# Adding the normalised x on VectorE instead of TensorE, one-pass masks, halved one-hots and four output row buffers

## The chip, the cores and the metric

The kernel runs on one core of a Trainium2 chip. The metric is the device time of one execution in microseconds (us). TensorE does the matrix products, VectorE and ScalarE work on elements, GpSimd issues some of the transfers here, SyncE issues most of the others.

## What is computed

The reference is one layer: an adjacency with an own threshold for each row, applied to normalised x, and then a mixture of experts with rounded weights.

```python
x = x + _L0_xattn_ref(ctx_512, _layernorm(x), Wq, Wk, gamma_raw)
x = x + _L0_ffn_ref(_layernorm(x), router_w, gate_w, up_w, down_w)

def _L0_xattn_ref(h, adj_raw, Wq, Wk, gamma_raw):
    sim = einsum('bhnd,bhmd->bnm', Q, K) / (sqrt(d) * H)
    threshold = top_k(sim, int(n * 0.3))[0][:, :, -1:]
    A = sigmoid(sim) * (sim >= threshold)
    A = (A + swapaxes(A, -1, -2)) * 0.5
    gamma = sigmoid(gamma_raw)
    return (1.0 - gamma) * adj_raw + gamma * A

def _L0_ffn_ref(...):      # 8 experts, 2 for each token
    top_w, top_i = top_k(softmax(x @ router_w.T), 2)
    out += combine[:, e:e+1] * down(up(x_q) * square(relu(gate(x_q))))
```

x has 4 samples of 512 rows by 512 columns. In the first formula `adj_raw` is the normalised x. The weights are rounded to -1, 0 or 1 with a scale per matrix (a mean of magnitudes), activations to whole numbers of up to 127 with a scale per row.

## The kernel before

The 2048 rows of x are 16 tiles of 128 rows, 4 tiles (`RT`) to a sample. x stays in SBUF as `x_all`, the similarities as `sim`. Each engine runs a list of instructions written out by hand; semaphores join them. There are 24 weight matrices of 128x4096 values. A matrix is loaded by SyncE into one of four stages, its magnitudes are summed by ScalarE (`magnitude`, L731), TensorE adds the sums over the partitions (`weight_sums`, L526), VectorE makes the scale (`weight_scales`, L932), ScalarE or VectorE rounds (`rounded`), VectorE clips (`clip`, L948), and for 18 of them GpSimd stores the result to DRAM (L484). A stage can be loaded again once `rounded` has read it.

**Search.** VectorE looks for each row's threshold in four rounds of `count` (L1000), each with 16 counting passes (L1018). Between them stand the roundings and clips of three matrices. ScalarE has one `rounded` and three `magnitude` per round (L757).

**Samples.** For each sample b:

- VectorE: `thresholds(b)` (L1087) masks what lies above the found value, adds `sim`, and takes the eight largest; `adjacency(b)` (L1110) keeps the sigmoids at or above the threshold. Then it rounds a matrix, takes statistics (`x1_stats`) and maxima and minima (`x1_ends`) of the x1 tiles of sample b-1, clips two matrices, and makes `row_scales(b + 1)`: diagonal matrices `diag` of the coefficients `a1`.
- TensorE: `x_term` (L560) multiplies `diag` by the x tile, into a PSUM bank; `adjacency_term(b)` (L570) adds sig and its transpose to the same bank. For each x1 tile come four `transposes` (L581) and the `logits` (L592). Before sample b's first `x_term` stands `weight_sums`.
- ScalarE: `sigmoids(b)`, then `x1_rows(b - 1)` (L781): it reads each bank with the bias `b1` into `x_all` (`x1_out`), copies the transposed tiles (`copy_x1T`), and issues the store of the sample's x1 to the output. Then one `rounded` and two `magnitude`.

**Tail.** After the last sample VectorE computes the routing: the coefficients of the second normalisation, the two experts of each token, the ranks (with TensorE, L624 and L628), a running sum `ends` of the experts' tiles over eight values (L1205 to L1211), the place of each (token, expert) pair, and one-hot matrices (L1236 to L1239), which TensorE multiplies (L633) to get the list of tokens per tile. `rows_made(b)` (L1193) finishes the rounded rows of a sample, which SyncE stores to `token_rows`. GpSimd gathers from there (L493) once all are stored and `tile_tokens` is written.

**Expert loop.** There are 39 tiles of up to 128 tokens of one expert: transposes, gate and up products (L667), square and product, quantisation, transposes, down product (L687). ScalarE scales the result into one of two buffers `y_sb` (`scale_y`, L838), and GpSimd adds it to the output in DRAM (`add`, L497), each add after the one before has landed. `scale_y(i)` waits until the add of tile i-2 has landed (L842).

Of the kernel before, what the change touches and what calls it, by code (L numbers as in the profile page):

```python
# [17 lines left out]
ACT = mybir.ActivationFunctionType  # L18
AX = mybir.AxisListType
P = 128  # L20
# [33 lines left out]
def build(nc, x, ctxT, wqT, wkT, gamma, routerT, gateT, upT, downT, out):  # L54
# [22 lines left out]
    PAIRED = TT * TOPK  # L77
    MATS = 3
# [7 lines left out]
    EXPERTS_IN = 4  # L86
    ARENA = 13392
    SIM_SCALE = 1.0 / (float((D // 4) ** 0.5) * 4)
# [10 lines left out]
    with ctx:  # L99
# [113 lines left out]
        diag = [v.rearrange("p (t n) -> p t n", t=RT) for v in k_sb]  # L213
# [23 lines left out]
        y_sb = [carve(H) for _ in range(2)]  # L237
# [30 lines left out]
        s_diag = sem("row_scales_ready")  # L268
        s_diag_used = sem("row_scales_used")
# [18 lines left out]
        s_hot = sem("one_hots_made")  # L288
        s_places = sem("tokens_placed")
# [162 lines left out]
        def _(pool):  # L452
# [44 lines left out]
            def add(i):  # L497
                if i:
                    pool.wait_ge(s_added, 16 * i)
                pool.wait_ge(s_y_copied, 2 + i + 1)  # L500
                pool.indirect_dma_start(  # L501
                    sums[:, :], bass.IndirectOffsetOnAxis(ap=tile_tokens[:, i:i + 1], axis=0),
                    y_sb[i % 2], None, compute_op=ALU.add).then_inc(s_added, 16)

            SOONER = 6
            for i in range(SOONER):
                gather(i)
            for b in range(B):
                pool.wait_ge(s_x1_stored[b], 16)
# [7 lines left out]
        def _(pe):  # L517
# [42 lines left out]
            def x_term(b, t):  # L560

                pe.wait_ge(s_diag, b + 1)
                if b:
                    pe.wait_ge(s_x1, RT * (b - 1) + t + 1)
                last = nc.tensor.matmul(bank[2 + t][:, :], diag[b % 2][:, t, :], x_all[:, b * RT + t, :],  # L565
                                        start=True, stop=False)
                if t == RT - 1:
                    last.then_inc(s_diag_used, 1)

            def adjacency_term(b):  # L570

                pe.wait_ge(s_adj, RT * b + RT)
                for i in range(RT):
                    into = bank[2 + i]
                    nc.tensor.matmul(into[:, :], g_ident[:, :], sig[:, i, :], start=False, stop=False)
# [25 lines left out]
            for t in range(RT):  # L601
                x_term(0, t)
            adjacency_term(0)
            for b in range(1, B):
                weight_sums(group(13 + 2 * b))
                for t in range(RT):
                    x_term(b, t)
# [3 lines left out]
                logits(RT * b - 1)  # L611
                adjacency_term(b)
# [18 lines left out]
            pe.wait_ge(s_hot, 1)  # L631
            for n in range(PAIRED):
                last = nc.tensor.matmul(bank[2][:, 0:2 * TILES], place_hot[:, :, n],  # L633
# [84 lines left out]
        def _(act):  # L718
# [37 lines left out]

            for j in range(COUNTS):  # L757
                rounded(PER_ROUND * j)
                for n in range(PER_ROUND * j + 2, PER_ROUND * j + 5):
                    magnitude(n)  # L760

            def sigmoids(b):

                for t in range(RT):
                    nc.scalar.activation(sig[:, t, :], sim[:, RT * b + t, :], ACT.Sigmoid).then_inc(s_sig, 1)

            def x1_out(i):

                act.wait_ge(s_x1p, i + 1)
                nc.scalar.activation(x_all[:, i, :], bank[2 + i % RT][:, :], ACT.Identity,  # L770
                                     bias=b1[:, i:i + 1]).then_inc(s_x1, 1)
# [9 lines left out]
            def x1_rows(b):  # L781

                first = RT * b
                x1_out(first)
                for t in range(1, RT):
                    x1_out(first + t)
                    copy_x1T(first + t - 1)
# [3 lines left out]
                copy_x1T(first + RT - 1)  # L791
# [8 lines left out]
            for b in range(1, B):  # L800
                act.wait_ge(s_x1p, RT * b)
                sigmoids(b)
                x1_rows(b - 1)
# [4 lines left out]
            nc.scalar.activation(g_rest_exp[:, :], g_sig[:, :], ACT.Exp)  # L808
            x1_rows(B - 1)
# [28 lines left out]
            def scale_y(i, par):  # L838
                act.wait_ge(s_y, 1 + i + 1)
                act.wait_ge(s_osc, i + 1)  # L840
                if not (isinstance(i, int) and i < 2):
                    act.wait_ge(s_added, 16 * i - 16)  # L842
                act.wait_ge(s_gamma, 1)
                nc.scalar.activation(y_sb[par], bank[6 + par][:, :], ACT.Copy, scale=osc[par]).then_inc(s_y_copied, 1)  # L844
# [28 lines left out]
        def _(dve):  # L873
# [109 lines left out]
            chain.note(V.tensor_scalar(b1[:, :], nw[:, 0, 0, :], g_rest[:, :], -1.0, ALU.mult, ALU.mult))  # L983
# [78 lines left out]
            def x1_stats(b, ends=False):  # L1062

                for i in range(RT * b, RT * b + RT):
                    dve.wait_ge(s_x1, i + 1)
                    chain.note(V.bn_stats(st[:, 0, i, :], x_all[:, i, :]))
                    if ends:
                        chain.note(V.tensor_reduce(x1_max[:, i:i + 1], x_all[:, i, :], AX.X, ALU.max))
                        chain.note(V.tensor_reduce(x1_min[:, i:i + 1], x_all[:, i, :], AX.X, ALU.min))

            def x1_ends(b):

                tiles = slice(RT * b, RT * b + RT)
                chain.note(V.tensor_reduce(x1_max[:, tiles], x_all[:, tiles, :], AX.X, ALU.max))
                chain.note(V.tensor_reduce(x1_min[:, tiles], x_all[:, tiles, :], AX.X, ALU.min))

            def row_scales(b):

                if b >= 2:
                    dve.wait_ge(s_diag_used, b - 1)  # L1080
                for t in range(RT):
# [312 lines left out]
```

## Time and profile before

| | us |
|---|---|
| median of 3 runs | 530.75 |
| all runs | 531.23, 523.3, 530.75 |
| the profiled execution, its own time | 524.02 |
| its span | 522.3 |

| engine | busy us | share |
|---|---|---|
| TensorE (PE) | 346.1 | 66% |
| VectorE (DVE) | 441.4 | 85% |
| ScalarE (ACT) | 355.1 | 68% |
| GpSimd (POOL) | 133.9 | 26% |

The mean granted clock of TensorE is 0.826 of full speed. The span is cut at about 134 us (the search ends), 230 us (the last sample's statistics end) and 268 us (the first expert product). In the timeline a row is one instruction or several of a kind; where neighbours overlap, the distance between starts says more than the duration. In brackets stands the idle time of the engine before the row, and what ended it.

### The profile page before, as it was taken

What the parts mean: (1) busy time and instruction counts of PE and PEld (TensorE: products, weight loads), DVE (VectorE), ACT (ScalarE), POOL (GpSimd) and SP (SyncE); (2) the same over time, 40 slices, a digit from 0 to 9 for tenths busy, and PEclk for the clock granted to TensorE, in tenths of its full rate; (3) what the DMA queues carried; (4) which work ended last, traced back from release to release, by engine and by line L of the source; (5) the groups of instructions that cost most, each with busy time, mean ns of one, the idle gap of its engine ahead of it and who ended that gap; (6) DMA issues with size and microseconds to landing.
All of it is one profiled execution on the core that took longest, in us unless ns stands there. A gap on an engine that the chain in (4) does not pass through costs nothing.

```text
span 522.3 us, 7802 instructions
## 1 busy us (share of the span) xinstructions
PE 346.1 (66%) x1940; PEld 193.5 (37%) x1940; DVE 441.4 (85%) x1045; ACT 355.1 (68%) x424; POOL 133.9 (26%) x118
## 2 busy tenths in 40 slices
PE   5920000000288696961358999999999999999970
PEld 2410000000155464751324555444544555555430
DVE  5889997989799999988898888888878888888850
ACT  3689295655785958758646777767767777777740
POOL 6000100000010000000061434445444554554231
PEclk9975555555598888985559999999999999999995
DMA  6999999999949978350419966757765545444323
GB/s 188 379 429 345 380 376 402 408 408 407 398 168 424 418 285 334 105 219 1 164 45 387 337 151 175 163 116 205 212 169 121 85 69 83 70 65 76 44 41 40
DMA packets 24661, 116.10 MB, mean 222 GB/s; under 512 B 2929, under 2 KB 5233, under 8 KB 17713
## 3 DMA queue, kind: packets, MB, share of 16 engines
q1 hardware_dynamic: 12288, 76.74, 38.9%
q0 software_dynamic: 10224, 34.71, 26.9%
q10 hardware_dynamic: 2112, 4.19, 2.2%
q8 instruction: 20, 0.33, 0.3%
q14 instruction: 17, 0.13, 0.1%
HBM read 79.81 MB, written 35.83 MB: 221 GB/s over the span
## 4 chain that ended last, share of the span: by engine, by line
PE 35%; DVE 23%; issue 14%; DMA 13%; ACT 8%; POOL 4%; DVEq 0%; POOLq 0%; SPq 0%; ACTq 0%
PE bank L667 16%; PE bank L687 8%; DMA rounded_weights<-w_out 6%; DVE arena L1018 5%; ACT w_junk L731 3%; DMA arena<-x_in 3%; PE bank L565 3%; DVE w_out L945 3%; POOL arena L493 3%; DVE w_out L951 2%; DMA out<-arena,tile_tokens 2%; PE bank L677 2%; POOL out L501 1%; PE bank L588 1%; PE bank L596 1%
## 5 line engine op out<-in xcount | busy, mean ns | idle before, releaser
L667 PE MATMUL bank<-arena_w,arena 128*128 x624 | 142.9, 383 | 1.5 <-issue 1.3
L501 POOL DMA_INDIRECT out<-arena,tile_tokens x39 | 69.2, 1774 | 119.2 <-DMA out<-arena,tile_tokens 105.9
L731 ACT ACTIVATE w_junk<-arena_w 128x4096 int8<-128x4096 f32 x24 | 86.7, 3612 | 6.5 <-DMA arena_w<-upT_in 5.8
L667 PEld LDWEIGHTS bank<-arena_w,arena 128*128 128x128 bf16 x624 | 60.1, 99 | 68.2 <-issue 5.4
L532 PE MATMUL bank<-abs_part,ones_f 128*128 128x1 f32 (+2 forms) x36 | 9.4, 330 | 102.5 <-DVE wscale L939 58.0
L687 PE MATMUL bank<-arena_w,arena 128*128 x312 | 73.7, 379 | 1.4 <-ACT arena L836 1.3
L826 ACT ACTIVATE arena<-bank 128x512 f32<-128x512 f32 x78 | 46.7, 598 | 39.2 <-PE bank L667 39.2
L1286 DVE TENSOR_TENSOR arena<-bank,arena 128x512 f32<-128x512 f32 x78 | 53.6, 688 | 23.1 <-ACT arena L830 22.9
L493 POOL DMA_INDIRECT arena<-token_rows,tile_tokens x39 | 45.3, 1161 | 83.2 <-DMA token_rows<-arena 63.6
L484 POOL DMA_DIRECT2D rounded_weights<-w_out x18 | 10.3, 576 | 177.6 <-DVE w_out L951 177.4
L1293 DVE TENSOR_REDUCE arena<-arena 128x1 f32<-128x1024 f32 x39 | 47.6, 1220 | 4.0
L830 ACT ACTIVATE arena<-arena 128x512 f32<-128x512 f32 x78 | 49.2, 631 | 2.5
L738 ACT ACTIVATE w_out<-arena_w,wscale 128x4096 int16<-128x4096 f32 x7 | 26.0, 3709 | 34.2 <-DVE wscale L939 34.2
L532 PEld LDWEIGHTS bank<-abs_part,ones_f 128*128 128x128 f32 x36 | 8.2, 284 | 104.8 <-issue 64.9
L1018 DVE TENSOR_SCALAR_CACHE_REDUCE arena<-arena_w,now 128x512 f32<-128x512 f32 x64 | 44.2, 743 | 0.1
L844 ACT ACTIVATE arena<-bank,arena 128x512 f32<-128x512 f32 x39 | 26.8, 687 | 22.7 <-DMA out<-arena,tile_tokens 17.6
L836 ACT COPY arena<-bank 128x1024 bf16<-128x1024 bf16 x39 | 38.8, 995 | 2.1 <-PE bank L677 2.1
L687 PEld LDWEIGHTS bank<-arena_w,arena 128*128 128x128 bf16 x312 | 29.1, 98 | 29.5 <-issue 2.2
L1297 DVE TENSOR_SCALAR arena<-arena 128x1024 f32<-128x1024 f32 x39 | 30.5, 781 | 1.4
L945 DVE TENSOR_SCALAR w_out<-arena_w,wscale 128x4096 int16<-128x4096 f32 x11 | 25.9, 2352 | 5.2 <-DMA rounded_weights<-w_out 4.7
L1300 DVE TENSOR_SCALAR arena<-arena 128x1024 bf16<-128x1024 f32 x39 | 27.1, 696 | 2.2
L565 PE MATMUL bank<-arena 128*128 128x512 f32 x32 | 24.1, 864 | 7.1 <-ACT arena L770 7.1
(218 smaller groups left out, 584.7 us busy)
## 6 DMA issues: line engine op xcount, KB each, us to landing
rounded_weights<-w_out POOLq DMA_DIRECT2D x18, 1024.0 KB, 10.5
arena_w<-gateT_in SPq DMA_DIRECT2D x8, 2048.0 KB, 12.0
arena_w<-upT_in SPq DMA_DIRECT2D x8, 2048.0 KB, 9.9
arena_w<-downT_in SPq DMA_DIRECT2D x8, 2048.0 KB, 12.3
arena_w<-rounded_weights SPq DMA_DIRECT2D x12, 1024.0 KB, 7.5
arena_w<-rounded_weights SPq DMA_DIRECT2D x12, 512.0 KB
arena<-x_in SPq DMA_DIRECT2D x4, 1024.0 KB, 7.4
out<-arena ACTq DMA_DIRECT2D x4, 1024.0 KB, 8.5
```

The lines of the kernel that those rows point to most:

```text
L493: pool.indirect_dma_start(xr_f[i % ROWS_AHEAD], None, rows_dram[:, :], bass.IndirectOffsetOnAxis(ap=tile_tokens[:, i:i + 1], axis=0)).then ...
L501: pool.indirect_dma_start(sums[:, :], bass.IndirectOffsetOnAxis(ap=tile_tokens[:, i:i + 1], axis=0), y_sb[i % 2], None, compute_op=ALU.add ...
L565: last = nc.tensor.matmul(bank[2 + t][:, :], diag[b % 2][:, t, :], x_all[:, b * RT + t, :], start=True, stop=False)
L667: last = nc.tensor.matmul(bank[2 * hf + m][:, :], xT[par][:, k, :], slot_w[:, bass.ds(at + (m * WLEN + k * I + hf * 512), 512)], start=(k ...
L687: last = nc.tensor.matmul(bank[6 + par][:, :], aT[par][:, k, :], slot_w[:, bass.ds(at + (2 * WLEN + k * H), H)], start=(k == 0), stop=(k = ...
L731: nc.scalar.activation(w_junk[:, :], stage[stage_of[n]], ACT.Abs, accum_out=abs_part[:, n:n + 1]).then_inc(s_abs, 1)
L826: nc.scalar.activation(relu_sb[hf], bank[2 * hf][:, :], ACT.Relu).then_inc(s_act_order, 1)
L830: nc.scalar.activation(sq_sb[hf], relu_sb[hf], ACT.Square).then_inc(s_sq, 1)
L945: V.tensor_scalar(rounded_int(n), stage[stage_of[n]], wscale[:, n:n + 1], 1.0, ALU.mult, ALU.min).then_inc(s_w8[stage_of[n]], 1)
L1018: chain.note(V.tensor_scalar(junk[i % RT], sim[:, i, :], now[:, 0, i:i + 1], None, ALU.is_gt, ALU.add, accum_out=now[:, 1, i:i + 1]))
L1286: V.tensor_tensor(act_sb[:, hf * 512:(hf + 1) * 512], bank[2 * hf + 1][:, :], sq_sb[hf], ALU.mult).then_inc(s_act, 1)
L1293: chain(V.tensor_reduce(top, act_sb, AX.X, ALU.max, apply_absolute_value=True))
```

## The change

- In each round of the search ScalarE normalises the four x tiles of one sample in place (`normalised`), after the first of the round's three `magnitude`.
- `x_term`, `diag`, `row_scales` and ScalarE's `x1_out` go. `adjacency_term` now starts the bank itself. VectorE's new `x1_out` adds the bank to the normalised x and takes the maximum of each row in the same instruction. It stands between `thresholds(b)` and `adjacency(b)`, for sample b-1; of `x1_ends` the minimum stays.
- On TensorE `weight_sums` moves behind the transposes and logits; on VectorE `weight_scales` moves behind `adjacency`. ScalarE copies the transposed tiles, then issues the store of x1.
- `sim` is scaled by 2^-40, so that one operation, sim - (sim > now), masks: what lies above becomes about -1. The sigmoid undoes the scale.
- Tail: one scan for the running sum; the one-hots in two halves of 16 pairs, with three of the four `rows_made` between them and the first ahead of the ranks.
- Loop: `y_sb` has four buffers, and `scale_y(i)` waits for the add of tile i-4. GpSimd waits for the stores of x1 before the first gathers, no longer before the first add.

```diff
@@ tensor
             weight_sums(group(13))
-            for t in range(RT):
-                x_term(0, t)
             adjacency_term(0)
             for b in range(1, B):
-                weight_sums(group(13 + 2 * b))
                 for t in range(RT):
-                    x_term(b, t)
                     transposes(RT * (b - 1) + t)
                     if t:
                         logits(RT * (b - 1) + t - 1)
                 logits(RT * b - 1)
+                weight_sums(group(13 + 2 * b))
                 adjacency_term(b)
...
+                if n % HALF == 0:
+                    pe.wait_ge(s_hot, n // HALF + 1)
@@ scalar
+            def normalised(b):
+                act.wait_ge(s_coefs, 1)
+                for i in range(RT * b, RT * b + RT):
+                    nc.scalar.activation(x_all[:, i, :], x_all[:, i, :], ACT.Identity, bias=b1[:, i:i + 1],
+                                         scale=a1[:, i:i + 1]).then_inc(s_normalised, 1)
             for j in range(COUNTS):
                 rounded(PER_ROUND * j)
-                for n in range(PER_ROUND * j + 2, PER_ROUND * j + 5):
-                    magnitude(n)
+                magnitude(PER_ROUND * j + 2)
+                normalised(j)
+                magnitude(PER_ROUND * j + 3)
+                magnitude(PER_ROUND * j + 4)
...
+                if i >= OUT_ROWS:
+                    act.wait_ge(s_added, 16 * (i - OUT_ROWS + 1))
@@ vector
+            def x1_out(i):
+                dve.wait_ge(s_normalised, i + 1)
+                dve.wait_ge(s_x1p, i + 1)
+                V.tensor_tensor_reduce(x_all[:, i, :], bank[2 + i % RT][:, :], x_all[:, i, :], 1.0, LOWEST,
+                                       ALU.add, ALU.max, x1_max[:, i:i + 1]).then_inc(s_x1, 1)
...
-                        chain.note(V.tensor_scalar(below[t % 2], sim[:, i, :], now[:, 0, i:i + 1], LOWEST,
-                                                   ALU.is_gt, ALU.mult))
-                        chain.note(V.tensor_tensor(below[t % 2], below[t % 2], sim[:, RT * b + t, :], ALU.add))
+                        chain.note(V.scalar_tensor_tensor(below[t % 2], sim[:, i, :], now[:, 0, i:i + 1], sim[:, i, :],
+                                                          ALU.is_gt, ALU.subtract, reverse1=True))
...
             for b in range(1, B):
                 chain.restart()
                 thresholds(b)
-                weight_scales(group(13 + 2 * b))
+                for i in range(RT * (b - 1), RT * b):
+                    x1_out(i)
                 adjacency(b)
+                weight_scales(group(13 + 2 * b))
                 rounded(13 + 2 * b)
-                x1_stats(b - 1)
-                x1_ends(b - 1)
+                for i in range(RT * (b - 1), RT * b):
+                    x1_stats(i)
+                x1_ends(RT * (b - 1), RT)
                 clip(13 + 2 * b)
-                if b < B - 1:
-                    row_scales(b + 1)
                 clip(14 + 2 * b)
...
+            x1_out(RT * (B - 1))
+            for i in range(RT * (B - 1), TT):
+                if i + 1 < TT:
+                    x1_out(i + 1)
+                x1_stats(i)
+                x1_ends(i, 1)
...
+            rows_made(0)
             dve.wait_ge(s_rank, 1)
...
+            chain(V.tensor_tensor_scan(end, ones_f[:, 0:E], tiles, 0.0, ALU.mult, ALU.add))
```

VectorE, one sample of the loop over b, from the masks to the weights, in the kernel before (`arena` holds the masked copies, sig and x, `arena_w` sim and the staged weights, `m` the eight largest):

```order
L1096 TENSOR_SCALAR arena<-arena_w,now 128x512 x2
L1101 TENSOR_TENSOR arena<-arena,arena_w 128x512 x2
L1105 MAX m<-arena 128x8 x2
...
L1108 TENSOR_REDUCE thr<-pick 128x4
L937 TENSOR_SCALAR wmean<-bank 128x2
L939 RECIPROCAL wscale<-wmean 128x2
L1115 SCALAR_TENSOR_TENSOR arena<-arena_w,thr,arena 128x512 x4
...
L1074 TENSOR_REDUCE x_max<-arena 128x4
L1075 TENSOR_REDUCE x_min<-arena 128x4
...
L1082 TENSOR_SCALAR arena<-ident_f,a 128x128 x4
```

The same place in the changed kernel, with one of the four sums; the two `ISA` rows on L1063 are `x1_out` and the reading of its maximum:

```order
L1084 SCALAR_TENSOR_TENSOR arena<-arena_w,now 128x512 x2
L1089 MAX m<-arena 128x8 x2
...
L1092 TENSOR_REDUCE thr<-pick 128x4
L1063 ISA arena,x_max<-bank,arena 128x512
L1063 ISA x_max 128x1
...
L1099 SCALAR_TENSOR_TENSOR arena<-arena_w,thr,arena 128x512 x4
L934 TENSOR_SCALAR wmean<-bank 128x2
L936 RECIPROCAL wscale<-wmean 128x2
L942 TENSOR_SCALAR w_out<-arena_w,wscale 128x4096
L1069 BN_STATS st<-arena 128x6 x4
L1073 TENSOR_REDUCE x_min<-arena 128x4
```

The addition after the mask (L1101), the maximum (L1074) and the diagonals (L1082) are gone; four `x1_out` have come ahead of `adjacency` (L1099), and the weight scale (L934, L936) now follows it.

TensorE, from the diagonal products of a sample (L565) to its neighbours' sum, in the kernel before (`x4` counts the four blocks of a tile; L532 is `weight_sums`):

```order
L532 MATMUL bank<-abs_part,ones_f 128x2
L565 MATMUL bank<-arena 128x512
L588 MATMUL bank<-ident_f,arena 128x128 x4
L565 MATMUL bank<-arena 128x512
L588 MATMUL bank<-ident_f,arena 128x128 x4
L596 MATMUL bank<-router_c,arena 128x8 x4
L565 MATMUL bank<-arena 128x512
L588 MATMUL bank<-ident_f,arena 128x128 x4
L596 MATMUL bank<-router_c,arena 128x8 x4
L565 MATMUL bank<-arena 128x512
L588 MATMUL bank<-ident_f,arena 128x128 x4
L596 MATMUL bank<-router_c,arena 128x8 x8
```

The same place in the changed kernel (L581 transposes, L589 logits, L535 `weight_sums`, L568 and L570 the neighbours' sum):

```order
L581 MATMUL bank<-ident_f,arena 128x128 x8
L589 MATMUL bank<-router_c,arena 128x8 x4
L581 MATMUL bank<-ident_f,arena 128x128 x4
L589 MATMUL bank<-router_c,arena 128x8 x4
L581 MATMUL bank<-ident_f,arena 128x128 x4
L589 MATMUL bank<-router_c,arena 128x8 x8
L535 MATMUL bank<-abs_part,ones_f 128x2
L568 MATMUL bank<-arena,g_ident 128x512
L570 MATMUL bank<-g_ident,arena 128x128 x4
```

`weight_sums` has moved from ahead of the sample's products to behind its last logits.

VectorE, the tail, around the one-hots in the kernel before (L1197 is `rows_made`, L1239 writes `place_hot`):

```order
L1197 TENSOR_SCALAR arena<-arena 128x4x512 x2
L1229 CAST w_out<-small 128x16 x2
...
L1236 TENSOR_TENSOR w_out<-tile_wide,w_out 128x1248
L1237 TENSOR_SCALAR w_out<-w_out,one_based 128x1248
L1238 TENSOR_TENSOR w_out<-w_out,first_token 128x1248
L1239 TENSOR_TENSOR w_out<-place_wide,w_out 128x4096
L1241 ISA
L1197 TENSOR_SCALAR arena<-arena 128x4x512 x2
```

The same place in the changed kernel (L1185 is `rows_made`, L1221 writes half of `place_hot`):

```order
L1220 TENSOR_TENSOR w_out<-tile_wide,w_out 128x39x16
L1221 TENSOR_TENSOR w_out<-place_wide,w_out 128x128x16
L1224 TENSOR_SCALAR w_out<-w_out,one_based 128x39x16
L1226 TENSOR_TENSOR w_out<-w_out,first_token 128x39x16
L1185 TENSOR_SCALAR arena<-arena 128x4x512 x3
L1220 TENSOR_TENSOR w_out<-tile_wide,w_out 128x39x16
...
L1224 TENSOR_SCALAR w_out<-w_out,one_based 128x39x16
L1226 TENSOR_TENSOR w_out<-w_out,first_token 128x39x16
```

The pair of `rows_made` ahead of the one-hots is gone from there, and three stand between the two halves.

## Rows read from the trace of the kernel before

**Rows 1.** Busy time by stretch: PE, PEld, DVE, ACT, POOL, granted clock, DMA share, GB/s.
```profile
84.00:108.00 24.00, 1.70 (x6) 1.50 (x6) 20.74 (x53) 14.72 (x7) 1.46 (x3) 0.50 1.01 417
177.00:199.00 22.00, 17.06 (x89) 12.06 (x90) 21.78 (x33) 15.95 (x16) 1.20 (x2) 0.84 0.87 336
```

**Rows 2.** Timeline, VectorE, sample stage: start, duration (us), line, operation, tiles.
```profile
154.30 0.88 DVE L1096 TENSOR_SCALAR arena<-arena_w,now 128x512 f32<-128x512 f32 x2
...
176.67 0.88 DVE L1096 TENSOR_SCALAR arena<-arena_w,now 128x512 f32<-128x512 f32 x2
...
178.67 1.28 DVE L1105 MAX8 m<-arena 128x8 f32<-128x512 f32 x2
...
184.03 2.72 DVE L1115 SCALAR_TENSOR_TENSOR arena<-arena_w,thr,arena 128x512 f32<-128x512 f32 x4
...
191.30 2.27 DVE L1074 TENSOR_REDUCE x_max<-arena 128x4 f32<-128x2048 f32 x1
...
196.81 0.94 DVE L1082 TENSOR_SCALAR arena<-ident_f,a 128x128 f32<-128x128 f32 x4
```

**Rows 3.** Timeline, ScalarE, the same stage.
```profile
181.51 1.24 ACT L770 ACTIVATE arena<-bank,b 128x512 f32<-128x512 f32 x2
...
205.33 1.24 ACT L770 ACTIVATE arena<-bank,b 128x512 f32<-128x512 f32 x2
```

**Rows 4.** Timeline, TensorE, the same stage.
```profile
184.16 1.06 PE L588 MATMUL bank<-ident_f,arena 128*128 128x128 f32 x4
...
188.92 0.60 PE L588 MATMUL bank<-ident_f,arena 128*128 128x128 f32 x4
189.36 0.96 PE L596 MATMUL bank<-router_c,arena 128*128 128x8 f32 x8
```

**Rows 5.** Busy time by stretch, 1 us each (columns as in Rows 1).
```profile
182.00:183.00 1.00, 0.67 (x1) 0.50 (x2) 1.00 (x3) 0.76 (x2) 0.00 (x0) 0.50 1.04 442
...
186.00:187.00 1.00, 1.00 (x5) 0.37 (x4) 1.00 (x3) 0.44 (x1) 0.00 (x0) 0.63 0.86 363
```

**Rows 6.** Timeline, VectorE, end of the sample stage.
```profile
219.83 1.23 DVE L951 TENSOR_SCALAR arena_w<-arena_w 128x4096 bf16<-128x4096 int16 x1 [0.33 <-ACT arena_w L738]
...
229.07 0.67 DVE L1069 TENSOR_REDUCE x_min<-arena 128x1 f32<-128x512 f32 x1
```

**Rows 7.** The page, costliest groups: a VectorE operation with one operand in PSUM.
```profile
L1286 DVE TENSOR_TENSOR arena<-bank,arena 128x512 f32<-128x512 f32 x78 | 53.6, 688 | 23.1 <-ACT arena L830 22.9
```

**Rows 8.** Timeline, VectorE, the tail.
```profile
244.20 0.17 DVE L1202 TENSOR_SCALAR ends_i<-bank 128x8 int32<-128x8 f32 x1 [0.80 <-PE bank L628]
...
244.81 0.17 DVE L1205 COPY ends<-ends 128x8 f32<-128x8 f32 x1
...
247.66 1.29 DVE L1197 TENSOR_SCALAR arena<-arena 128x2048 bf16<-128x2048 int16 x2
...
251.78 2.28 DVE L1239 TENSOR_TENSOR w_out<-place_wide,w_out 128x4096 bf16<-128x4096 bf16 x1
...
259.09 0.20 DVE L1266 COPY w_out<-bank 128x39 f32<-128x39 f32 x1 [0.87 <-PE bank L633]
```

**Rows 9.** Timeline, TensorE, the tail.
```profile
254.18 4.88 PE L633 MATMUL bank<-w_out 128*128 128x78 bf16 x32 [10.01 <-DVEq L1241]
```

**Rows 10.** Timeline, GpSimd, the first gather of token rows.
```profile
261.31 2.57 POOL L493 DMA_INDIRECT arena<-token_rows,tile_tokens  x1 [63.59 <-DMA token_rows<-arena]
```

**Rows 11.** Timeline, ScalarE, expert loop: scaling of output rows.
```profile
286.96 0.69 ACT L844 ACTIVATE arena<-bank,arena 128x512 f32<-128x512 f32 x1 [0.69 <-PE bank L687]
...
292.81 0.69 ACT L844 ACTIVATE arena<-bank,arena 128x512 f32<-128x512 f32 x1
```

**Rows 12.** Timeline, ScalarE, the third-last tile of the loop.
```profile
501.30 0.69 ACT L844 ACTIVATE arena<-bank,arena 128x512 f32<-128x512 f32 x1 [0.28 <-PE bank L687]
```

**Rows 13.** Timeline, GpSimd: adding rows to the output, in DRAM.
```profile
413.00 1.59 POOL L501 DMA_INDIRECT out<-arena,tile_tokens  x1 [2.07 <-DMA out<-arena,tile_tokens]
...
449.94 1.68 POOL L501 DMA_INDIRECT out<-arena,tile_tokens  x1 [2.29 <-DMA out<-arena,tile_tokens]
```

More of the change, by code:

```diff
@@ L77, in build @@
     PAIRED = TT * TOPK
+    HALF = PAIRED // 2
     MATS = 3
@@ L236, in build @@
         aT = [carve(I // 2).bitcast(BF16).rearrange("p (k n) -> p k n", k=KI) for _ in range(2)]
-        y_sb = [carve(H) for _ in range(2)]
+        y_sb = [carve(H) for _ in range(OUT_ROWS)]
         fs = [carve(1) for _ in range(2)]
@@ L502, in add @@
                     sums[:, :], bass.IndirectOffsetOnAxis(ap=tile_tokens[:, i:i + 1], axis=0),
-                    y_sb[i % 2], None, compute_op=ALU.add).then_inc(s_added, 16)
+                    y_sb[i % OUT_ROWS], None, compute_op=ALU.add).then_inc(s_added, 16)
             SOONER = 6
+            for b in range(B):
+                pool.wait_ge(s_x1_stored[b], 16)
             for i in range(SOONER):
                 gather(i)
-            for b in range(B):
-                pool.wait_ge(s_x1_stored[b], 16)
             for i in range(TILES):
@@ L574, in adjacency_term @@
                     into = bank[2 + i]
-                    nc.tensor.matmul(into[:, :], g_ident[:, :], sig[:, i, :], start=False, stop=False)
+                    nc.tensor.matmul(into[:, :], g_ident[:, :], sig[:, i, :], start=True, stop=False)
                     for j in range(RT):
@@ L783, in x1_rows @@
                 first = RT * b
[L784 to L787, printed above, removed]
                 act.wait_ge(s_x1, first + RT)
@@ L790, in x1_rows, with copies @@
                               x_all[:, first:first + RT, :]).then_inc(s_x1_stored[b], 16)
-                copy_x1T(first + RT - 1)
+            def copies(b):
+                for t in range(RT):
+                    copy_x1T(RT * b + t)
             rounded(12)
@@ L1060, in _, with x1_stats, x1_ends @@
             V.engine_nop().then_inc(s_searched, 1)
[L1062 to L1081, printed above, removed]
-                    chain.note(V.tensor_scalar(diag[b % 2][:, t, :], ident_f[:, :], a1[:, RT * b + t:RT * b + t + 1],
-                                               None, ALU.mult))
-                chain.settle()
-                V.engine_nop().then_inc(s_diag, 1)
+            def x1_out(i):
[3 more added lines that the diff above has]
+                                       ALU.add, ALU.max, x1_max[:, i:i + 1]).then_inc(s_x1, 1)
+            def x1_stats(i):
+                dve.wait_ge(s_x1, i + 1)
+                chain.note(V.bn_stats(st[:, 0, i, :], x_all[:, i, :]))
+            def x1_ends(i, n):
+                chain.note(V.tensor_reduce(x1_min[:, i:i + n], x_all[:, i:i + n, :], AX.X, ALU.min))
             def thresholds(b):
@@ L1204, in _ @@
             chain(V.tensor_copy(tiles, ends_i[:, 0, :]))
-            chain.note(V.tensor_copy(ends[:, 1, :], tiles))
-            chain.note(V.tensor_copy(ends[:, 2, :], tiles))
-            chain.settle()
-            src, dst = 1, 2
-            for step in (1, 2, 4):
-                chain.note(V.tensor_copy(ends[:, dst, 0:step], ends[:, src, 0:step]))
-                chain(V.tensor_tensor(ends[:, dst, step:E], ends[:, src, step:E], ends[:, src, 0:E - step], ALU.add))
-                src, dst = dst, src
-            end = ends[:, src, :]
+            chain(V.tensor_tensor_scan(end, ones_f[:, 0:E], tiles, 0.0, ALU.mult, ALU.add))
             chain(V.tensor_tensor(first_row[:, :], end, tiles, ALU.subtract))
```

70 lines of the change are left out of this document (28 added, 42 removed).

## The prediction

> **What bounds the kernel now.** I read the page's slices first: no engine is full everywhere, so the run falls into four stages with different limits, and each edit has to be priced in its own stage. The median of the runs shown is 530.75 us, but the sum is made against the profiled execution, 524.0 us (span 522.3), which lies with the run of 523.3 and 7 us below the two others.
>
> *Search (about 40 to 134 us).* In a round of the search the DMA engines are busy throughout and VectorE nearly so, while ScalarE has work for 14.7 us of 24 [rows 1]. ScalarE has room here.
>
> *Samples (134 to 230 us).* VectorE is busy 21.8 us of 22 in the third stretch of rows 1. From the masks of sample 1 to those of sample 2 it needs 22.37 us [rows 2]. ScalarE comes round every 23.82 us [rows 3], because it reads each x1 tile from PSUM and then waits for TensorE to transpose it. So two engines are tied, and the last sample ends where VectorE waits for ScalarE [rows 6].
>
> *Tail (230 to 268 us).* A chain of small VectorE operations, which ends in the one-hots, the token list and the first gather [rows 8 to 10].
>
> *Expert loop (268 us to the end).* An undisturbed tile takes 292.81 - 286.96 = 5.85 us [rows 11], set by TensorE. From tile 0 to tile 36 that should be 36 x 5.85 = 210.6 us; it is 501.30 - 286.96 = 214.3 [rows 11, 12]. 3.7 us are lost.
>
> **Search: 0.** ScalarE gets four activations of 128x512 in each of four rounds, at the 0.62 us of its present ones [rows 3], 2.5 us a round. It is idle 9.3 us there [rows 1], and the `rounded` on which the next weight loads hang stays ahead of them. Without that cover, it would be 10 us in all.
>
> **Samples, VectorE.** A pair of masks and additions takes 178.67 - 176.67 = 2.00 us; one fused operation is priced by the other fused compare, four in 2.72 us [rows 2], so a pair is 1.32 with the overlap of 0.08 between neighbours. That saves 0.68, and 1.36 for a sample's two pairs. The row scales (0.98 with their wait) and the maximum (2.19, net of overlap) go [rows 2]. `x1_out` comes: PSUM plus SBUF with a maximum beside. The nearest row is the product from PSUM, 0.69 [rows 7]; I take 0.70 a tile, 2.8 a sample. Its bounds are 0.6 (a plain maximum a tile, 2.27 for four [rows 2]) and 0.86 (one separate accumulator read longer). The work of a sample is then 22.37 - 0.98 - 1.36 - 2.19 + 2.8 = 20.6 us.
>
> **Samples, the new wait.** The weight sum for the next `rounded` now stands on TensorE behind the transposes and logits of four x1 tiles, and those wait for `x1_out`. VectorE has only `adjacency` (2.63) to do meanwhile, so it asks for the sum 2.8 + 2.6 = 5.4 us after its first `x1_out` starts. Behind it queue both engines' `rounded`, the statistics and the clips. With TensorE at 2.4 GHz a tile costs 189.36 - 188.92 = 0.44 for transposes and 0.81 for logits (0.96 less its overlap) [rows 4]; 0.8 for the first tile to arrive, 4 x 1.25 and 0.2 for the sum make 6.0, a wait of 0.6. But the diagonal products, which warmed TensorE, are gone. Before, it began at 182.3 at 1.2 GHz and rose at about 186.7 [rows 5], 4.3 us of work later. Transposes at 1.2 GHz take 0.86 [rows 4]. The logits have no row there: between 0.81 (unchanged) and 1.6 (doubled like the transposes). I take 1.6, as they are matmuls too. Then 4.3 us buy 1.75 tiles, the other 2.25 take 2.8, and the sum is there after 0.8 + 4.3 + 2.8 + 0.2 = 8.1, a wait of 2.7. With 0.81 it is 1.7. In sample 1 the burst follows `adjacency_term(0)` closely, so 0.6 there and 2.7 in samples 2 and 3. The neighbours' sum that TensorE makes afterwards is hidden under the 23.3 - 8.1 = 15 us that are left of a sample: before, all of TensorE's work in a stretch of 22 us was 17.1 [rows 1], and the diagonal products, transposes and logits come off that. ScalarE's sigmoids lie there too.
>
> The Trainium skill ("TensorE: Matmul & The Clock Gate", HAM oscillation) warns of just this: a kernel whose matmul bursts are separated by long waits starts each burst at 1.2 GHz. The trace agrees with it in rows 5. By that rule with no recovery inside the burst one gets the third rival below.
>
> **Samples, sum.** Sample 1's masks start at 154.30 less one 1.36 and two sets of row scales (0.92 + 0.98): 151.0. Then 21.2 + 23.3 + 23.3 give 218.8 against 221.0 for the end of the last clip (219.83 plus 1.14) [rows 6]. The last four tiles take 0.70 + 0.6 + 0.6 each (sum, statistics, minimum), 7.6, so statistics end at 226.4 instead of 229.7 [rows 6]. **-3.3 us.** Both engines' weights and DMAs move along with this; loads and stores of a sample are no larger than before.
>
> **Tail.** Eight small steps of a running sum, 0.20 - 0.13 apart and 1.08 us in all from 244.81 [rows 8], become one scan of about 0.2: -0.88. The first `rows_made` goes into VectorE's idle 0.80 before the ranks, and half of the pair of 1.21 at 247.66 with it: -0.6. VectorE's wait of 0.87 for the placing matmuls falls away [rows 8]: their first half (4.88 / 2 [rows 9]) runs under three `rows_made`, the second ends 2.4 us after the last one-hot, under the tables, which take 258.2 - 254.1 - 1.2 = 2.9 us ([rows 8]: from the end of place_hot to the wait, less the second pair of `rows_made`). Halving adds four fixed costs, +0.25. The 16-wide halves keep their rate, I assume; if they fell to one element a cycle, the half price of place_hot, 1.14 [rows 8], would double twice: +2.3. The gather at 261.31 waits for the store of the last token rows [rows 10]; that store now leaves ahead of the second half of the one-hots, so the gather follows the tokens. **-2.1 us.**
>
> **Loop.** VectorE and TensorE work as before. `scale_y` waits for the add four tiles back instead of two. The adds into DRAM are one chain; in the quiet part one takes (449.94 - 413.00) / 7 = 5.28 us [rows 13], less than 5.85, so they fall behind only in the stretch with expert loads and catch up later. Four buffers cover about 11 us of lag. **-3.7 us**, if tile 36's add is not itself late: 449.94 is tile 27's, nine more at 5.28 end at 497.5, and the row is ready at 501.3 - 3.7 + 0.7 = 498.3. The margin is 0.8.
>
> **Sum.** 524.0 - 3.3 - 2.1 - 3.7 = **515** us.
>
> **Rivals.**
> 1. *No wait for the sum.* TensorE stays at, or soon returns to, 2.4 GHz: 0.6 in all three samples, 4.2 us less: **511**. For it: the old transposes and logits held the high clock to the end of the stage. Against: several us without matmul work before each burst.
> 2. *The adds bind.* The other edits work, but the chain of adds is late at the end, or GpSimd's gathers queue behind late adds: no 3.7, **519**. For it: a margin of 0.8. Against: the catching up seen in rows 13.
> 3. *TensorE stays at 1.2 GHz throughout the samples.* The sum comes after 0.8 + 4 x 2.46 + 0.2 = 10.8, a wait of 5.4 three times. Statistics then end at 151.0 + 3 x 26.0 + 7.6 = 236.6, 6.9 late, and less 5.8 for tail and loop the run takes **525**: slower than before. It decides from a wait of 5.0 us a sample on, (235.5 - 151.0 - 7.6) / 3 - 20.6. Against: the rise after 4.3 us in rows 5.
> 4. *The 7 us between executions.* They may lie anywhere; if the median falls among the long ones, the same saving gives **522**.
>
> **How the numbers follow.** Forecast 0.47; rival 1 0.15; rival 2 0.12; rival 3 0.06; rival 4 0.20. The range goes from 510 to 523: it leaves out rival 3 and the tails. Over 2% (about what a measurement of this kernel tells from no change) below 530.75 is 520.1. The forecast and rivals 1 and 2 are under it, if the median of before stays among the long executions; against 524.0 the forecast is only 1.7% less. So faster 0.50, within 2% 0.47, slower 0.03.
>
> **What would show it.** Right: a sample on VectorE of about 21 and then 23 us, with an idle piece before the weight scale that ends with TensorE; granted clock low at the start of each burst; `x1_out` at 0.7; the gather about 5 us earlier; no idle before the scaling of output rows; 5.85 a tile throughout. Wrong: an `x1_out` well over 0.8, a mask over 0.7, halved one-hots at the full price, ScalarE in place of VectorE ending the search rounds.

## The result: slower where faster was forecast, and the profile after

| | before | after |
|---|---|---|
| median, us | 528.99 (4 runs, 523.3 to 531.23) | 536.25 (4 runs, 532.45 to 539.18) |
| profiled execution, us | 524.0 | 539.2 |

The ratio is 1.0158, 95% interval 1.0101 to 1.0214; a repetition on another chip gave 1.0146 (1.0079 to 1.0213). Medians are over all runs, ratios over the fast ones alone, those within 1.5% of the fastest of their kernel. That is slower, clear of no change, but by less than the 2% that the prediction asks of a slower kernel. The forecast was 515. Stage by stage, in the two profiled executions:

| us | before | forecast | after | missed by |
|---|---|---|---|---|
| end of the search | 134.3 | 134.3 | 138.5 | 4.2 |
| to the end of the statistics | 95.4 | 92.1 | 104.9 | 12.8 |
| to the first gather | 31.6 | 29.5 | 30.1 | 0.6 |
| to the scaling of tile 0 | 25.6 | 25.6 | 25.5 | -0.1 |
| tile 0 to tile 36 | 214.3 | 210.6 | 217.4 | 6.8 |

Together 24.3 us, which is 539.2 - 515 within rounding. Over half of it lies in the samples. The two profiled executions are 15.2 us apart and the medians only 7.3; the ratio is worth some 8. The samples and the tail differ by 9.5 - 1.5 = 8.0 between the two profiles, so the 4.2 of the search and the 3.1 of tile 0 to tile 36 may be spread between executions (experiments 5 and 6). After the change, VectorE's waits from 140 to 236 us (engine, line, what it waited for: us in total, times, longest):

```profile
DVE wmean L934 <- PE bank L535: 18.9, 3, 6.3
```

The forecast had 0.6 + 2.7 + 2.7 = 6.0 for these three waits; the 12.9 us more make up the 12.8 of the table. VectorE's timeline shows what stands around one of them:

```profile
154.96 1.41 DVE L1084 SCALAR_TENSOR_TENSOR arena<-arena_w,now 128x512 f32<-128x512 f32 x2
156.29 1.28 DVE L1089 MAX8 m<-arena 128x8 f32<-128x512 f32 x2
...
181.84 1.41 DVE L1084 SCALAR_TENSOR_TENSOR arena<-arena_w,now 128x512 f32<-128x512 f32 x2
...
187.57 0.69 DVE L1063 CUSTOM_DVE_ANT_0 arena<-bank,arena 128x512 f32<-128x512 f32 x1
...
188.19 0.69 DVE L1063 CUSTOM_DVE_ANT_0 arena<-bank,arena 128x512 f32<-128x512 f32 x1
...
190.02 2.73 DVE L1099 SCALAR_TENSOR_TENSOR arena<-arena_w,thr,arena 128x512 f32<-128x512 f32 x4
199.06 0.16 DVE L934 TENSOR_SCALAR wmean<-bank 128x2 f32<-128x2 f32 x1 [6.31 <-PE bank L535]
```

The parts answer to [rows 2] almost as priced: the two masks of a pair take 156.29 - 154.96 = 1.33 together, where masks and additions took 2.00; `x1_out` (L1063) takes 0.61 from start to start, against the 0.70 taken. But from masks to masks it is 26.88 us, 4.5 longer than before. The cause is on TensorE in the same stretch, in the burst (a sample's transposes and logits), and in the granted clock (windows: PE, PEld, DVE, ACT, POOL, clock, DMA share, GB/s):

```profile
188.32 1.97 PE L581 MATMUL bank<-ident_f,arena 128*128 128x128 f32 x8 [7.54 <-DVE x_max L1063]
190.12 1.88 PE L589 MATMUL bank<-router_c,arena 128*128 128x8 f32 x8
191.85 1.09 PE L581 MATMUL bank<-ident_f,arena 128*128 128x128 f32 x4
192.73 1.72 PE L589 MATMUL bank<-router_c,arena 128*128 128x8 f32 x8
194.30 1.09 PE L581 MATMUL bank<-ident_f,arena 128*128 128x128 f32 x4
195.19 3.42 PE L589 MATMUL bank<-router_c,arena 128*128 128x8 f32 x16
198.46 0.57 PE L535 MATMUL bank<-abs_part,ones_f 128*128 128x2 f32 x2
```

```profile
161.00:162.00 1.00, 0.55 (x3) 0.56 (x4) 1.00 (x5) 0.43 (x1) 0.00 (x0) 0.75 1.00 426
166.00:167.00 1.00, 1.00 (x8) 1.00 (x6) 0.00 (x0) 0.58 (x1) 0.00 (x0) 0.50 1.00 418
...
192.00:193.00 1.00, 1.00 (x6) 1.00 (x7) 0.75 (x2) 0.02 (x1) 0.00 (x0) 0.50 0.34 131
197.00:198.00 1.00, 1.00 (x6) 1.00 (x7) 0.00 (x0) 0.00 (x0) 0.00 (x0) 0.50 1.03 387
203.00:204.00 1.00, 1.00 (x9) 0.76 (x8) 1.00 (x3) 1.00 (x2) 0.00 (x0) 1.00 0.86 147
```

TensorE begins 0.75 us after the first `x1_out`, works without a gap for 10.1 us at 1.2 GHz, and only then adds up the weights (L535). It was at 2.4 GHz again in the neighbours' sum, some 14 us after the burst began. VectorE had asked at 190.02 + 2.73 = 192.75. The same happens in sample 1, whose burst starts at 161.45 while the clock falls. In [rows 5] the burst began with the diagonal products, and the clock rose in it.

The tail, as against [rows 8 to 10] (VectorE's scan, TensorE's two halves of the placing, GpSimd's first gather):

```profile
258.44 0.17 DVE L1194 TENSOR_TENSOR_SCAN ends<-ones_f,ends 128x8 f32<-128x8 f32 x1
...
261.71 1.22 DVE L1221 TENSOR_TENSOR w_out<-place_wide,w_out 128x2048 bf16<-128x2048 bf16 x1
...
263.67 2.57 PE L624 MATMUL bank<-w_out 128*128 128x78 bf16 x16 [5.88 <-DVE w_out L1226]
267.69 2.56 PE L624 MATMUL bank<-w_out 128*128 128x78 bf16 x16 [1.45 <-DVE w_out L1226]
...
273.50 1.58 POOL L496 DMA_INDIRECT arena<-token_rows,tile_tokens  x1 [64.66 <-DMA token_rows<-arena]
```

The writing of the token list, first in the changed kernel, then in the kernel before:

```profile
271.24 0.20 DVE L1253 SCALAR_TENSOR_TENSOR tile_tokens<-w_out 128x39 int32<-128x39 f32 x1
```

```profile
259.83 0.20 DVE L1269 SCALAR_TENSOR_TENSOR tile_tokens<-w_out 128x39 int32<-128x39 f32 x1
```

The halved one-hots keep their rate: 1.14 from start to start for half of the 2.28 in [rows 8]. The token list (L1253) is complete at 271.44, 28.0 us after the end of the statistics; before it took 260.03 - 229.7 = 30.3. The gather's recorded start comes 1.0 to 2.1 us after the list, a little different in every profile.

In the loop the scaling of output rows (ScalarE, L841) is 5.85 apart where nothing disturbs it, as in [rows 11], and tile 36 now stands at 516.43, the answer to [rows 12]. Three intervals are long, 8.14, 7.65 and 7.25. The first of them, on ScalarE, on GpSimd, on TensorE, and in windows:

```profile
299.03 0.69 ACT L841 ACTIVATE arena<-bank,arena 128x512 f32<-128x512 f32 x1 [0.68 <-PE bank L678]
304.88 0.69 ACT L841 ACTIVATE arena<-bank,arena 128x512 f32<-128x512 f32 x1
...
369.38 0.69 ACT L841 ACTIVATE arena<-bank,arena 128x512 f32<-128x512 f32 x1
377.52 0.69 ACT L841 ACTIVATE arena<-bank,arena 128x512 f32<-128x512 f32 x1
...
516.43 0.69 ACT L841 ACTIVATE arena<-bank,arena 128x512 f32<-128x512 f32 x1 [0.35 <-PE bank L678]
```

```profile
360.14 1.62 POOL L504 DMA_INDIRECT out<-arena,tile_tokens  x1 [2.21 <-DMA out<-arena,tile_tokens]
362.06 0.99 POOL L496 DMA_INDIRECT arena<-token_rows,tile_tokens  x1 [0.30 <-issue]
369.92 1.59 POOL L504 DMA_INDIRECT out<-arena,tile_tokens  x1 [6.87 <-DMA out<-arena,tile_tokens]
...
370.99 0.40 PE L642 MATMUL bank<-ident_b,arena 128*128 128x128 bf16 x4 [1.65 <-DMA arena<-token_rows,tile_tokens]
```

```profile
365.00:370.00 5.00, 4.34 (x27) 1.99 (x24) 4.21 (x11) 3.98 (x6) 0.08 (x1) 1.00 1.03 361
370.00:375.00 5.00, 3.71 (x20) 1.85 (x21) 2.83 (x8) 1.88 (x4) 2.69 (x3) 1.00 0.51 84
```

While an expert's weights come in, the DMA engines are full at 361 GB/s. The add that went out at 360.14 holds GpSimd until 369.92 (9.8 us, where those of [rows 13] take 5.3), and the gather of 362.06 lands late too: TensorE can use its rows only at 370.99, after a wait of 1.65. Such waits of TensorE were not in the sum. A long add alone is not new, as one took 329.22 - 318.96 = 10.3 us in the kernel before:

```profile
318.96 2.05 POOL L501 DMA_INDIRECT out<-arena,tile_tokens  x1 [2.31 <-DMA out<-arena,tile_tokens]
329.22 1.68 POOL L501 DMA_INDIRECT out<-arena,tile_tokens  x1 [6.92 <-DMA out<-arena,tile_tokens]
```

### The profile page after: what moved, and what is told of

The parts are those of the page before. It is cut to its first block, busy times and chain, and to the rows that moved or that the text cites. A ratio compares the mean times of both kernels' runs of the same rounds, so it can differ in the third digit from the quotient of the medians.

```text
span 537.4 us, 7720 instructions
## 1 busy us (share of the span) xinstructions
PE 348.8 (65%) x1908; PEld 204.2 (38%) x1908; DVE 432.2 (80%) x1035; ACT 358.9 (67%) x424; POOL 131.5 (24%) x118
## 4 chain that ended last, share of the span: by engine, by line
PE 37%; DVE 30%; DMA 15%; issue 12%; POOL 2%; ACT 0%; DVEq 0%; POOLq 0%; SPq 0%
PE bank L658 17%; PE bank L678 8%; DMA rounded_weights<-w_out 6%; DVE arena L1015 5%; DVE w_out L942 4%; PE bank L589 4%; DMA arena<-token_rows,tile_tokens 3%; DMA arena<-x_in 3%; DVE w_out L948 3%; PE bank L668 2%; PE bank L581 2%; DVE arena L1084 2%; DVE m L1089 2%; DVE x_min L1073 2%; DVE st L1069 2%
## 5 line engine op out<-in xcount | busy, mean ns | idle before, releaser
L504 POOL DMA_INDIRECT out<-arena,tile_tokens x39 | 67.0, 1717 | 125.4 <-DMA out<-arena,tile_tokens 107.7
L535 PE MATMUL bank<-abs_part,ones_f 128*128 128x1 f32 (+2 forms) x36 | 10.2, 351 | 98.5 <-DVE wscale L936 53.5
L496 POOL DMA_INDIRECT arena<-token_rows,tile_tokens x39 | 43.5, 1114 | 85.2 <-DMA token_rows<-arena 64.7
L487 POOL DMA_DIRECT2D rounded_weights<-w_out x18 | 11.9, 666 | 187.1 <-DVE w_out L948 186.9
L535 PEld LDWEIGHTS bank<-abs_part,ones_f 128*128 128x128 f32 x36 | 9.2, 315 | 100.2 <-issue 60.3
L841 ACT ACTIVATE arena<-bank,arena 128x512 f32<-128x512 f32 x39 | 26.8, 687 | 5.8 <-PE bank L678 4.8
L773 ACT COPY arena<-bank 128x512 f32<-128x512 f32 x16 | 9.4, 585 | 29.5 <-PE bank L581 29.4
```

The lines of the kernel that those rows point to most:

```text
L496: pool.indirect_dma_start(xr_f[i % ROWS_AHEAD], None, rows_dram[:, :], bass.IndirectOffsetOnAxis(ap=tile_tokens[:, i:i + 1], axis=0)).then ...
L504: pool.indirect_dma_start(sums[:, :], bass.IndirectOffsetOnAxis(ap=tile_tokens[:, i:i + 1], axis=0), y_sb[i % OUT_ROWS], None, compute_op= ...
```

## The experiments

Theory A: behind the burst, the weight sum keeps VectorE waiting; A1: it does so for long because this burst stays at 1.2 GHz. Theory B, for the loop: four buffers remove the waits for adds, and late gathers come in their place. The rivals are in each expectation. Ratios are to the kernel before on the same chip, with their 95% intervals.

**1. The weight sums first again.** One call moved back, on TensorE:

```diff
             for b in range(1, B):
+                weight_sums(group(13 + 2 * b))
                 for t in range(RT):
 ...
-                weight_sums(group(13 + 2 * b))
                 adjacency_term(b)
```

> The changed kernel with one thing undone: the weight sum of each sample stands on TensorE ahead of the sample's transposes and logits again, the rest of the change stays. Theory A (the place of the weight sum costs the time): the three waits of VectorE between adjacency and the weight scale, 6.8 us each in the changed kernel, go to under 0.5, a sample on VectorE takes 20.7 us in place of 27, and the run is some 18 us shorter than the changed kernel, about 518 us, although TensorE's clock stays low in the burst. Theory B (ScalarE or the low clock would hold the samples anyway, through the copies of the transposed tiles): the wait moves to another place, a sample stays over 25 us and less than 6 us are gained.

> The changed kernel with the weight sums first on TensorE again, repeated. Ratio to before 0.983, so 18 us or 0.033 less than the changed kernel on the same chip. If the first comparison owed something to its chip, the distance is under 0.025.

> The changed kernel itself, beside the next two on one chip. It should repeat: ratio to before 1.01 to 1.02, 535 to 538 us where before is at 527.

517.47 us, 0.9835 (0.9741 to 0.9928). Again, beside the changed kernel (536.57, 1.0146): 518.08, 0.9844 (0.978 to 0.9907). The ratios are 0.030 to 0.032 apart, so one call moved is worth 16 to 17 us, a little less than the 18 expected. (The expectations put each wait at 6.8 us; the rows above have 6.3.) VectorE's timeline, one sample:

```profile
171.33 1.41 DVE L1084 SCALAR_TENSOR_TENSOR arena<-arena_w,now 128x512 f32<-128x512 f32 x2
...
179.51 2.74 DVE L1099 SCALAR_TENSOR_TENSOR arena<-arena_w,thr,arena 128x512 f32<-128x512 f32 x4
182.17 0.15 DVE L934 TENSOR_SCALAR wmean<-bank 128x2 f32<-128x2 f32 x1
...
192.07 1.41 DVE L1084 SCALAR_TENSOR_TENSOR arena<-arena_w,now 128x512 f32<-128x512 f32 x2
```

No wait, and a sample of 20.74 us; the prediction's work without wait was 20.6. In this kernel the clock is low during much of the burst too (0.50 from 181 to 190 us), and it costs VectorE nothing, as it does not wait for the burst. Theory A is shown.

**2. TensorE kept busy ahead of the burst.** 8 products of 128x384 before the burst of sample 1, 40 before the two others, into an unused part of a bank:

```diff
             for b in range(1, B):
+                keep_busy(8 if b == 1 else 40)
                 for t in range(RT):
                     transposes(RT * (b - 1) + t)
```

> The changed kernel, order and all, with matmuls of no use (128x384 bf16 into columns of a PSUM bank that nobody reads) put on TensorE just ahead of each sample's transposes: 8 for sample 1, 40 for samples 2 and 3, which fill its idle time of about 7 us. Theory A1 (the low clock makes the burst long): the granted clock is 1.0 in the burst, logits of a tile take 0.8 us in place of 1.5 to 1.7, the burst 6 us in place of 10, and VectorE waits 1 to 3 us for the weight sum in place of 6.8; the run is 10 to 12 us shorter than the changed kernel, about 525. Theory A2 (the burst is long by its dependencies with ScalarE's copies, whatever the clock): the wait stays over 5 us and the run within 4 us of the changed kernel.

523.88 us, 0.9986 (0.9911 to 1.006): by the ratios 8 to 9 us under the changed kernel, somewhat less than the 10 to 12 expected. The waits for the weight sum, and windows in two bursts:

```profile
DVE wmean L943 <- PE bank L535: 8.3, 3, 4.9
```

```profile
184.00:185.00 1.00, 1.00 (x10) 1.00 (x11) 1.00 (x4) 0.44 (x1) 0.00 (x0) 0.98 0.95 401
185.00:186.00 1.00, 1.00 (x7) 1.00 (x6) 1.00 (x2) 0.22 (x1) 0.00 (x0) 0.50 0.97 410
...
211.00:212.00 1.00, 1.00 (x12) 1.00 (x11) 1.00 (x3) 0.59 (x1) 0.00 (x0) 1.00 0.00 0
```

The bursts of samples 1 and 3 ran at 2.4 GHz throughout, 5.8 us each, and the waits were 1.7 us. That of sample 2 began fast and fell back while TensorE was fully busy, and the wait was 4.9. So 18.9 us of waits became 8.3, and where the clock stayed high 6.3 became 1.7: A1 holds, and the clock is 4.6 of the 6.3. The other 1.7 belong to the order.

**3. The old products back in the burst.** Is it the missing products that leave the clock low? Their shape again, the result overwritten:

```diff
                 for t in range(RT):
+                    product_again(b, t)      # bank[2 + t] = ident_f x x_all tile, 128x512
                     transposes(RT * (b - 1) + t)
```

> The changed kernel, with a 128x512 product of the shape of the old diagonal products ahead of each tile's transposes in the three bursts (its result is overwritten). Theory A1 (the old products were what lifted TensorE's clock; transposes and 8-column logits alone do not): granted clock 0.50 for the first 4 to 5 us of a burst and 1.00 after, as before the change; with four products more the burst is about 10 us, as before and as in the changed kernel without them, so VectorE's wait for the weight sum stays near 6 us and the execution near 537 us. Rival (the products have nothing to do with it; the changed program is held at the low level for another reason): 0.50 throughout, a burst of 10.2 + 4 x 1.0 = 14 us, a wait of 10 us three times, some 548 us.

536.98 us, one run. Windows:

```profile
191.00:192.00 1.00, 1.00 (x2) 0.23 (x1) 1.00 (x2) 0.41 (x1) 0.00 (x0) 0.50 0.72 303
192.00:193.00 1.00, 1.00 (x6) 0.71 (x5) 0.22 (x1) 0.00 (x0) 0.00 (x0) 0.60 0.00 0
193.00:194.00 1.00, 1.00 (x11) 1.00 (x10) 0.00 (x0) 0.59 (x1) 0.00 (x0) 1.00 0.00 0
```

The burst began at 187.89 and the clock rose near 192.8, 4.9 us later; it then held through transposes and logits to the end. That is [rows 5] again. In the two other bursts the clock was high again 4.7 and 4.1 us after their start. The waits were 6.53, 7.29 and 6.89 us: the products cost what the clock gave back, and a little more. The rival, a burst of 14 us and 548 us, falls. So the rise that the prediction counted on belonged to the work that the change took out: with the products the clock rose in three bursts of three, in the changed kernel in none of three.

**4. Two output row buffers in the changed kernel, `OUT_ROWS = 2`.**

> The changed kernel with two output row buffers in place of four, so that scaling a row waits for the add two tiles back. Theory C (with four buffers the adds fall further behind, and the gathers that stand behind them on GpSimd come late, so TensorE waits for rows): from the first to the 37th scaled row 214 us in place of 217.4, no waits of TensorE for gathered rows of over 1 us there, the run about 3 us shorter than the changed kernel. Rival (the late gathers come from where the expert loads fall, not from the buffers): TensorE's waits for rows stay and scaling waits for adds besides, the run 3 us longer than the changed kernel.

536.34 us, 1.0215 (1.014 to 1.0289), against 1.0158 and 1.0146 with four: 0.6 to 0.7% or some 3 us more, with intervals that overlap. Nothing and the forecast 3.7 both fit that. ScalarE then waits for adds, between 295 and 511 us:

```profile
ACT arena L841 <- DMA out<-arena,tile_tokens: 21.6, 15, 2.6
```

With four buffers this wait was nearly gone, and TensorE waited for rows instead, 3.8 us in all in the changed kernel's profile and not at all here. From tile 0 to tile 36 it took 214.5 us here against 217.4. That is theory C in the profile, but the run was not the 3 us shorter that theory C asked for, so neither side of this expectation came true.

**5. Normalising in the kernel before.** 16 activations with a result that nothing uses, in the search:

```diff
                 magnitude(PER_ROUND * j + 2)
+                for i in range(RT * j, RT * j + RT):
+                    nc.scalar.activation(w_junk[:, 0:H], x_all[:, i, :], ACT.Identity, ...)
                 magnitude(PER_ROUND * j + 3)
```

> The kernel before with the 16 normalising activations of the changed kernel added in the search, their result going to a scratch tile that nobody reads. In the changed kernel's profile the search ended 3.1 us later than in the profile before. Theory D (ScalarE's extra work in the search is hidden, the 3 us are part of what differs from execution to execution): same time as the kernel before within 0.5%, the masks of the first sample start at 137 to 141 us. Rival E (the extra work delays the roundings on which loads and stores hang): 3 us longer than before in all rounds, 0.6%, and ScalarE's magnitudes end after VectorE asks for their sums.

527.84 us, 1.0047 (0.9967 to 1.0127): not to be told from nothing. The search ended between 132.7 and 138.8 us, at 135.7 on average, in the thirteen profiles of kernels that all have these activations there, and at 134.3 in the one profile of the kernel before. So the 4.2 us of the first table lie within the spread of executions; a cost of one or two us is not excluded. In the changed kernel four of these activations stand here on ScalarE's timeline:

```profile
95.53 2.92 ACT L752 ACTIVATE arena<-arena,b,a 128x512 f32<-128x512 f32 x4
98.35 3.60 ACT L722 ACTIVATE w_junk<-arena_w 128x4096 int8<-128x4096 f32 x1
```

That is (98.35 - 95.53) / 4 = 0.70 us for each.

**6. Gathers one tile sooner, on top of experiment 1: `SOONER = 7`,** in two of its three comparisons, and two row buffers without it.

> The changed kernel with the weight sums first on TensorE again, and GpSimd's gathers issued seven tiles ahead of the adds instead of six. Theory (the loop's lost time is late gathers behind late adds): the waits of TensorE for gathered rows (2.7 us in the profile with the sums first) go, tile 0 to tile 36 in about 211 us instead of 213.5, 515 us, ratio to before 0.98. Rival (adds and weight loads on the DMA engines bind, whatever the order of issue): the waits move to the scaling of output rows, tile 0 to 36 stays at 213 to 214 and the time at that of sums first alone, 0.983.

> Sums first, and gathers seven tiles ahead, repeated. If the earlier gathers are worth something (theory: up to 2.7 us, the waits for gathered rows in the loop), its median is 1 to 3 us under that of sums first alone on this chip, ratio to before 0.979; the rival, that they are worth nothing, gives the same ratio as sums first, within 0.003.

> The changed kernel with the weight sums first on TensorE again, and two output row buffers instead of four. By the prediction's loop term it loses 3.7 us to sums first with four: tile 0 to 36 at 217, ratio to before 0.99. Rival (the buffers are worth nothing or under 1 us, since what is not waited for in the scaling is waited for in the gathers): ratio within 0.003 of sums first with four, 0.983, with some 15 to 20 us of ScalarE waiting for adds.

| sums first, and | ratio |
|---|---|
| 4 buffers, gathers 6 ahead | 0.9835 (0.9741 to 0.9928), 0.9844 (0.978 to 0.9907) |
| 2 buffers, gathers 6 ahead | 0.9849 (0.9707 to 0.9991) |
| 4 buffers, gathers 7 ahead | 0.9788 (0.9678 to 0.9899), 0.9747 (0.9696 to 0.9798), 0.9783 (0.9733 to 0.9833) |
| 2 buffers, gathers 7 ahead | 0.9827 (0.9779 to 0.9874) |

On one chip the medians were 518.08 with six ahead and 513.38 with seven, 4.7 us less, more than the 1 to 3 expected. TensorE's waits for rows in those two, first with six ahead, then with seven:

```profile
PE bank L642 <- DMA arena<-token_rows,tile_tokens: 3.9, 3, 1.5
```

```profile
PE bank L642 <- DMA arena<-token_rows,tile_tokens: 2.6, 2, 1.3
```

The waits shrink by 1.3 us only, so they explain the direction at most, and not the size. The two profiled executions are 518.94 and 514.11 us, 4.8 apart, and 3.3 of that lie in the search, which ended at 136.3 and at 133.0 and which this edit does not touch. With seven ahead and four buffers, tile 0 to tile 36 took 214.1 to 215.3 us in three profiles, where six ahead took 213.5 and 217.2: single profiles scatter as widely as the effect. None reached 210.6. That earlier gathers make the run shorter is likely by the times; why, is not shown.

**7. What four buffers are worth then.**

> Sums first and gathers seven tiles ahead, with two output row buffers instead of four. If four buffers are worth the 3.7 us of the prediction's loop term once late gathers don't hide it, this one is 3 to 4 us over the same kernel with four, ratio to before near 0.982. The rival, that the adds into DRAM limit the stretch with either number of buffers, gives 0.975, the ratio with four.

> Sums first, gathers seven tiles ahead, four buffers, beside the kernel with two on one chip: ratio to before 0.975, some 513 us.

516.62 against 515.16 us, ratios 0.9827 and 0.9783: 1.5 to 2.3 us, under the forecast 3.7, with intervals that overlap. With six ahead it was 0.5 us (0.9849 against 0.984), and in experiment 4 some 3. With two buffers ScalarE waits for adds as before:

```profile
ACT arena L841 <- DMA out<-arena,tile_tokens: 18.4, 12, 4.3
```

The best version is the changed kernel with the sums first and gathers seven ahead: 513.4 to 515.2 us in three comparisons, 2.1 to 2.5% under the kernel before and nearly 4% under the changed one.

## Why the prediction was wrong

- **The step that failed: the new wait in the samples.** The prediction let the clock rise "4.3 us of work later" from [rows 5] and got 2.7 us, and it gave sample 1 only 0.6 because its burst follows closely. Measured: 6.29, 6.31 and 6.30. The rise in [rows 5] came in a burst led by the 128x512 products that this very change removes (experiment 3); transposes and 8-column logits alone stayed at 1.2 GHz for 10 us. The terms around it were good at 1.2 GHz: 0.75 us to the first tile (0.8), (198.46 - 188.32) / 4 = 2.54 us a tile (2.46). At 2.4 GHz a tile took 5.8 / 4 = 1.44 us in experiment 2, for 1.25, so even a warm burst would have left waits of 1.7, not 0.6.
- This is the third rival, priced at 5.4 us a wait and given a chance of 0.06. Measured were 6.3: the weight sum took 0.6 until VectorE could read it, not 0.2, four tiles 0.3 more, and VectorE asked 0.2 sooner. "It decides from a wait of 5.0 us" was right: 4.5 us lost per sample made the run slower. Its 525 us is still 14 short of the profile, and 11 of these are the search (4.2) and the loop (6.8).
- The Trainium skill ("TensorE: Matmul & The Clock Gate", Part 4: PE-mode transpose) says that transposes do not engage the high clock. The bursts agree: TensorE's busy share was 1.00 and the granted clock 0.50. But in [rows 4] and experiment 2 transposes ran at the high clock where it had risen before them, and no run here tells the transposes from the logits between them.
- **Masks, row scales, maximum, `x1_out`:** right. 20.74 us a sample without the wait, for 20.6.
- **Search: 0.** Right within the spread. Each activation took 0.70 us, not 0.62 (experiment 5).
- **Tail: -2.1.** Right: -2.3 from the end of the statistics to the token list, -1.5 to the recorded start of the gather, which stands 0.8 later behind the list than before. The scan came as priced.
- **Loop: -3.7.** Wrong. The step took every lost microsecond for the wait of `scale_y` for an add. That wait went; in this profile the stretch got 3.1 us longer, 6.8 from the forecast. The gaps of the three long intervals come to 5.5. The shortest stretch of all profiles is 213.5, and the comparisons of two and four buffers give 0.5 to 3 us for what was priced at 3.7. The second rival's mechanism, gathers that queue behind late adds, is seen in the profile, but experiment 6 does not show its size, and how the 6.8 split between it and the spread of executions stays open.
- **The fourth rival,** the 7 us between executions, is in the result: half of the 15.2 us between the two profiled executions is not in the medians. It does not touch the sign, as the ratio's interval lies above 1 in both comparisons.

## What to carry to other kernels

A short operation that another engine waits for belongs ahead of a long burst on its queue, and here one call in the wrong place turned a gain of 1.6% into a loss of 1.5%. A rate or a clock read from a trace belongs to the work that ran there: if the change takes part of that work out, price the rest at the lower level and see whether the sum still holds. Removing one wait in a chain of transfers (rows in, rows out) pays only as far as the next one in the same queue.

## What the hardware showed that was not expected

- TensorE fully busy with transposes (128x128 f32) and 8-column products stayed at 1.2 GHz for 10.1 us, and in experiments 1 and 2 fell from 2.4 to 1.2 GHz in the middle of such work, with no idle time of TensorE over 0.1 us in it.
- An addition of PSUM and SBUF with a maximum beside it, 128x512 f32, costs VectorE 0.61 us from start to start and is 0.69 long, as long as the plain product of such operands in [rows 7].
- From one indirect add into DRAM to the next it took 9.8 us instead of 5.3 while weight loads filled the DMA engines at 361 GB/s, and the rows of a gather issued in between could be used 370.99 - 362.06 = 8.9 us after its issue.
